# Attention's result added to x by DVE, right behind its normalisation, instead of by POOL

## The chip, the cores and the metric

The kernel runs on 1 core of a Trainium2 chip. The metric is device time in microseconds (us); before the change it is 925.31 us, the median of 3 runs (925.09 to 928.49). The engines are PE (matmuls and transposes), DVE (vector), ACT (activations and copies), POOL (GpSimd, which here also issues the indirect DMAs) and SP, whose queue issues the plain DMAs.

## The reference

x holds 2048 tokens (32 sequences of 64) of 256 channels in float32, ctx has the same shape. Four layers are applied, each to the layer norm of x and added to x. The third one is what the change touches:

```python
x = x + _L0_xattn_ref(_layernorm(x), ctx, ctx, ...)   # retention
x = x + _L0_ffn_ref(_layernorm(x), ...)               # 16 experts, top 6
x = x + _L1_xattn_ref(_layernorm(x), ctx, ctx)        # 16 heads of 16, causal softmax
x = x + _L1_ffn_ref(_layernorm(x), ...)               # shared + 16 experts, top 4
```

## The kernel before

Tokens are cut into NT = 16 tiles of 128 rows (two sequences each); x lies in SBUF as x[128, 16, 256], float32. Four tiles make a block. Each engine has its own list of instructions, and semaphores order them against each other; nothing is scheduled at run time.

The second attention layer is one loop, i = 0 to 17, written out on each engine, with the tiles staggered:

- PE: scores of tile i (L1547, two banks of PSUM), transposes of the normalised x for tile i+1 (L1236), the product of probabilities and values for tile i-2 (L1576, 32 small matmuls), transposes of the probabilities of tile i-1 (L1589).
- DVE: for tile i the scale and mask (L1150, from PSUM) and the row maxima (L1154), which release POOL by smax_ready; for tile i-2 the reciprocal (L1159) and the normalisation (L1161) of the attention's result into onorm[:, (i-2) % 2], which counts att_norm. In iterations 1 to 9 it then adds two partial sums of the first expert layer to a later tile of x (take_sums, L1129 and L1130: two SBUF inputs, 128x256 float32) and takes that tile's statistics. From i = 3 on it takes the statistics of tile i-3 for the fourth layer's norm (tile_stats, L832 and L838). Then comes work for the fourth layer's router by stages (low: L858; router_shift, router_softmax with L883, router_choose with L915).
- POOL: for tile t the shift, scores minus maxima in SBUF (L598, 128x1024), then the add of tile t-2 to x (add_attention, L587), which counts att_added. At t = 5 and 6 split_slab follows (L583, the low part of the shared expert's weights); at t = 3, 6, 7, 10, 11 and 15 a norm_scale stands ahead of the shift (four small instructions, L505 to L513). At t = 14 and 15 send_rows follows, 8 indirect DMAs each (L558). Behind the loop come the adds of tiles 14 and 15, norm_scale(3, 3), split_slab(2) and send_rows for blocks 1 to 3, 48 indirect DMAs, which the last expert layer needs.
- ACT: copies PSUM to SBUF (L761, L729, L625), takes the exponentials (L769) and normalises x (L644).
- SP: loads keys and sums; once att_added has reached 16 it loads the last layer's expert weights.

DVE waits for att_added in two places: at L1160, before onorm's buffer is written again, and at L1167, before the statistics of tile i-3. PE and ACT wait for att_norm.

Of the kernel before, what the change touches and what calls it, by code (L numbers as in the profile page):

```python
# [27 lines left out]
ALU = mybir.AluOpType  # L28
# [6 lines left out]
NT = TOK // P  # L35
# [39 lines left out]
def retention_mixture_layers(nc, x_d, ctxT_d, keys_d, vals_d, wh_d, wg_d, wo_d, gamma_d, beta_d, router_d,  # L75
# [5 lines left out]
    with ExitStack() as ctx:  # L81
        def sb(name, shape, dt=F32):
            return ctx.enter_context(nc.sbuf_tensor(name, shape, dt))

        def sem(name):
            return ctx.enter_context(nc.semaphore(name))


        x = sb("x", [P, NT, D])
# [80 lines left out]
        onorm = sb("onorm", [P, 2, D])  # L170
# [70 lines left out]
        def stage_of(j, i):  # L241

            return i - TPB * j - ROUTE_FROM
# [30 lines left out]
        def pair_bank(t):  # L274
# [12 lines left out]
            for n in ("var_ready", "rstd_ready", "xn_ready", "tr_done", "tr_evac"))  # L287
# [18 lines left out]
            pT_evac, pv_done, att_added = (sem(n) for n in (  # L306
                "first_keys_in", "s_done", "s_evac", "smax_ready", "shifted",
                "probs_ready", "pT_done", "pT_evac", "pv_done", "att_added"))
# [6 lines left out]
        att_norm, pads_ready, last_done, last_evac = (  # L315
            sem(n) for n in ("att_norm", "pads_ready", "last_done", "last_evac"))
# [24 lines left out]
        def at_least(eng, semaphore, value):  # L341

            if not isinstance(value, int) or value > 0:
                eng.wait_ge(semaphore, value)
# [147 lines left out]
        def _(pool):  # L492
# [8 lines left out]
            def norm_scale(ln, j):  # L501

                t = slice(TPB * j, TPB * (j + 1))
                pool.wait_ge(var_ready[ln], j + 1)
                chain(pool.tensor_scalar(var_eps[:, ln, t], mean_var[:, ln, t, 1], LN_EPS, None, ALU.add))  # L505
                if ln == 0:
                    pool.tensor_tensor(rstd[:, ln, t], var_eps[:, ln, t], minus_half[:, t], ALU.pow) \
                        .then_inc(rstd_ready[ln], 1)
                else:
                    below = offset[:, ln - 1, t]  # L510
                    pool.tensor_scalar(below, mean_var[:, ln, t, 0], -1.0, None, ALU.mult)
                    chain(pool.tensor_tensor(rstd[:, ln, t], var_eps[:, ln, t], minus_half[:, t], ALU.pow))
                    pool.tensor_tensor(below, below, rstd[:, ln, t], ALU.mult).then_inc(rstd_ready[ln], 1)  # L513
# [39 lines left out]
            def send_rows(ln, j, first, last):  # L553
                layer = ln // 2
                pool.wait_ge(idx_ready, nth(ln, j))
                for t in range(TPB * j + first, TPB * j + last):
                    for k in range(TOPK[layer]):
                        pool.indirect_dma_start(  # L558
                            region_d[layer], bass.IndirectOffsetOnAxis(ap=place_idx[:, t, k:k + 1], axis=0),
                            row_buf[:, t, :], None).then_inc(rows_out[j], 16)  # L560
# [19 lines left out]
            def split_slab(m):  # L580
                hi, lo = slab_halves(m)
                pool.wait_ge(slab_hi, m + 1)
                pool.tensor_tensor(lo, w_raw[:, m, :], hi.bitcast(F32), ALU.subtract).then_inc(slab_split, 1)  # L583

            def add_attention(t):
                pool.wait_ge(att_norm, t + 1)
                pool.tensor_tensor(x[:, t, :], x[:, t, :], onorm[:, t % 2], ALU.add).then_inc(att_added, 1)  # L587

            for t in range(NT):
                if t in (3, 6, 10):  # L590
                    norm_scale(2, (t + 2) // TPB)
                if t >= ROUTE_FROM and (t - ROUTE_FROM) % TPB == 0:
                    norm_scale(3, (t - ROUTE_FROM) // TPB)

                pool.wait_ge(smax_ready, t + 1)
                sc = probs[:, t % 2].rearrange("p (h k) -> p h k", h=HEADS)
                mx = smax[:, t % 2].unsqueeze(2).broadcast_to([P, HEADS, S])
                pool.tensor_tensor(sc, sc, mx, ALU.subtract).then_inc(shifted, 1)  # L598
                if t >= 2:
                    add_attention(t - 2)  # L600
                if t in (5, 6):
                    split_slab(t - 5)
                if t >= NT - 2:
                    send_rows(3, 0, 2 * (t - NT + 2), 2 * (t - NT + 2) + 2)
            for t in range(NT - 2, NT):
                add_attention(t)
            norm_scale(3, NBLK - 1)
            split_slab(2)
            for j in range(1, NBLK):
# [202 lines left out]
        def _(dve):  # L812
            count = [0]

            def chain(ins):

                count[0] += 1
                ins.then_inc(dve_chain, 1)
                dve.wait_ge(dve_chain, count[0])
# [35 lines left out]
            def low(ln, t):  # L855
                dve.wait_ge(tr_hi, TPB * (ln // 2) + t + 1)
                (hi, lo), cols = halves(ln, t // TPB), slice(P * (t % TPB), P * (t % TPB + 1))
                dve.tensor_tensor(lo[:, :, cols], tr_bank(ln, t).rearrange("p (k n) -> p k n", k=DK),  # L858
                                  hi[:, :, cols].bitcast(F32), ALU.subtract).then_inc(tr_evac[ln], 1)
# [77 lines left out]
            def row_places(ln, j):  # L937

                dve.wait_ge(place_done, nth(ln, j))
                own = mask[:, TPB * j:TPB * (j + 1)]  # L940
                chain(dve.tensor_tensor(placed[:], place_at(ln, j), own, ALU.mult))
                for t in range(TPB):
                    last = dve.max(place_top[:, t, :], placed[:, t, :])
                chain(last)
                dve.tensor_scalar(place_idx[:, TPB * j:TPB * (j + 1)], place_top[:], -1.0, None,
                                  ALU.add).then_inc(idx_ready, 1)
# [18 lines left out]
            for n in range(RH * NBLK):  # L965
                hd, j = n // NBLK, n % NBLK
# [17 lines left out]
            for i in range(NT + 3):  # L984
                if 1 <= i <= NT:
                    j = i - 1
# [12 lines left out]
                if i >= 3:  # L999
                    j = i - 3  # L1000
# [135 lines left out]
            def heads(t):  # L1136
                return probs[:, t % 2].rearrange("p (h k) -> p h k", h=HEADS)

            for i in range(NT + 2):
                stages = [(j, stage_of(j, i)) for j in range(NBLK - 1)]  # L1140
                for j, m in stages:
                    if m == 6:
                        row_places(3, j)
                    if m in (1, 2):
                        low(3, TPB * j + 2 * (m - 1))
                if i < NT:
                    dve.wait_ge(s_done, i + 1)
                    at_least(dve, pT_done, i - 1)
                    src = psum[:, 4 + 2 * (i % 2):6 + 2 * (i % 2), :].rearrange("p k (h s) -> p (k h) s", s=S)
                    dve.scalar_tensor_tensor(out=heads(i), in0=src, scalar=HD ** -0.5,  # L1150
                                             in1=floor[:].unsqueeze(1).broadcast_to([P, HEADS, S]),
                                             op0=ALU.mult, op1=ALU.max).then_inc(s_evac, 1)
                    dve.wait_ge(s_evac, i + 1)
                    dve.tensor_reduce(smax[:, i % 2], heads(i), AX, ALU.max).then_inc(smax_ready, 1)  # L1154
                if i >= 2:
                    j = i - 2
                    dve.wait_ge(pv_done, j + 1)
                    o = bank[1][:, 0:PAIRS * VW].rearrange("p (h w) -> p h w", w=HD + 1)
                    chain(dve.reciprocal(orec[:, j % 2], o[:, :, HD]))  # L1159
                    at_least(dve, att_added, j - 1)  # L1160
                    dve.tensor_tensor(onorm[:, j % 2].rearrange("p (h d) -> p h d", d=HD), o[:, :, 0:HD],  # L1161
                                      orec[:, j % 2].unsqueeze(2).broadcast_to([P, HEADS, HD]),
                                      ALU.mult).then_inc(att_norm, 1)
                for t in TAKEN.get(i, ()):
                    take_sums(t)
                if i >= 3:
                    dve.wait_ge(att_added, i - 2)  # L1167
                    tile_stats(3, i - 3)
                for j, m in stages:
                    if m in (1, 2):  # L1170
                        low(3, TPB * j + 2 * (m - 1) + 1)
                    if m == 3:
                        router_shift(3, j)
                    if m == 4:
                        router_softmax(3, j)
                        router_groups(3, j)
                    if m == 5:
                        router_choose(3, j)
                        router_norm(3, j)
# [616 lines left out]
```

## Time and profile before

| | before |
|---|---|
| median of 3 runs | 925.31 us |
| profiled execution | 927.17 us in all, span 925.3 us |
| mean granted clock of TensorE | 0.928 |
| PE busy | 795.1 us, 86% |
| DVE busy | 481.5 us, 52% |
| ACT busy | 315.1 us, 34% |
| POOL busy | 516.1 us, 56% |
| POOL's 16 adds of the attention (L587) | from 488.5 to 623.1 us |

The span runs from the first to the last instruction; all times in the rows are us from its start, from that one execution. The busy shares are averages over stages that have different limits, so the stretch from about 464 to 690 us is to be read by itself. "Idle before" in the timeline is time in which the engine did nothing ahead of the instruction, with what ended it.

### The profile page before, as it was taken

The page shows a single profiled execution, that of the slowest core. Times are in us where ns is not written, and L with a number is a line of the kernel's source. Part 1 is how long each engine was busy: PE and PEld are TensorE (multiplying, and loading weights), DVE is VectorE, ACT ScalarE, POOL GpSimd, SP SyncE. Part 2 cuts the span into 40 slices and gives each one's busy share as a digit, 9 for nine tenths or more (in the row PEclk, how much of TensorE's full clock was granted, in tenths as well). Part 3 has the DMA queues.
Part 4 walks back from the last instruction along what each step waited for, and adds up shares of the span by engine and source line. Part 5 has one row for each costly group of instructions (what it writes and reads, how often), then busy time and mean ns, then how long its engine had stood idle before and what let it go on. Part 6 is the DMA issues. An engine that isn't in the chain of part 4 may idle for free.

```text
span 925.3 us, 17234 instructions
## 1 busy us (share of the span) xinstructions
PE 795.1 (86%) x4397; PEld 588.1 (64%) x4417; DVE 481.5 (52%) x1333; ACT 315.1 (34%) x681; POOL 516.1 (56%) x495
## 2 busy tenths in 40 slices
PE   6877788999699999999966777769798999999980
PEld 3565667788477777777723445558675777777760
DVE  5365655776344444444446977635633444444434
ACT  4134354544133333333333435235221333333330
POOL 2166547777066666666633734567762666666660
PEclk9988889999799999999997979959999999999995
DMA  9900038797366776667589633219743666766658
GB/s 321 329 29 23 24 136 285 268 329 279 116 108 106 106 111 106 106 109 109 81 239 379 237 121 134 85 65 390 287 166 74 106 109 105 113 105 105 108 74 284
DMA packets 120715, 147.25 MB, mean 159 GB/s; under 512 B 34992, under 2 KB 105136, under 8 KB 118064
## 3 DMA queue, kind: packets, MB, share of 16 engines
q1 hardware_dynamic: 90192, 104.33, 36.1%
q0 software_dynamic: 30432, 41.83, 25.6%
q8 instruction: 42, 0.69, 0.3%
q14 instruction: 49, 0.40, 0.1%
HBM read 95.61 MB, written 58.49 MB: 167 GB/s over the span
## 4 chain that ended last, share of the span: by engine, by line
PE 50%; POOL 7%; DVE 7%; DMA 4%; issue 4%; SPq 2%; ACT 0%; POOLq 0%; DVEq 0%
PE psum L1491 22%; PE psum L1510 15%; POOL region L558 6%; PE psum L1482 4%; PE psum L1500 4%; PE psum L1547 2%; PE psum L1576 1%; DMA sums<-w_raw,meta 1%; DVE work L1150 1%; DVE x L1129 1%; DMA arena<-in_keys 1%; DMA arena<-last 1%; DMA last<-w_raw,meta 1%; DVE stats L832 1%; DVE smax L1154 1%
## 5 line engine op out<-in xcount | busy, mean ns | idle before, releaser
L1491 PE MATMUL psum<-arena,w_raw 128*128 x664 | 227.6, 466 | 1.6 <-DVE w_raw L1112 1.0
L576 POOL DMA_INDIRECT sums<-w_raw,meta x87 | 135.3, 1556 | 91.5 <-ACT w_raw L748 75.3
L616 POOL DMA_INDIRECT last<-w_raw,meta x79 | 123.0, 1557 | 90.7 <-DMA last<-w_raw,meta 34.1
L1510 PE MATMUL psum<-arena,w_raw 88*128 x664 | 170.6, 379 | 0.0
L558 POOL DMA_INDIRECT region<-arena,place_idx x136 | 138.3, 1017 | 40.9 <-issue 40.9
L1117 DVE COPY w_raw<-psum 88x256 f32<-88x256 f32 x166 | 69.8, 421 | 163.4 <-PE psum L1500 161.4
L1491 PEld LDWEIGHTS psum<-arena,w_raw 128*128 128x128 f32 x664 | 114.6, 193 | 38.7 <-issue 4.2
L748 ACT ACTIVATE w_raw<-psum,meta 128x256 f32<-128x256 f32 x166 | 78.7, 474 | 126.6 <-PE psum L1510 125.8
L1510 PEld LDWEIGHTS psum<-arena,w_raw 88*128 88x128 f32 x664 | 112.8, 190 | 9.2
L742 ACT ACTIVATE work<-psum 128x176 f32<-128x176 f32 x166 | 52.7, 318 | 170.0 <-PE psum L1491 170.0
L1112 DVE COPY w_raw<-psum 128x256 f32<-128x256 f32 x166 | 70.4, 424 | 73.5 <-PE psum L1482 73.5
L1500 PEld LDWEIGHTS psum<-ident,work 128*88 128x88 f32 x332 | 40.2, 122 | 46.6 <-issue 28.8
L598 POOL TENSOR_TENSOR work<-work,smax 128x1024 f32<-128x1024 f32 x16 | 30.4, 1902 | 69.2 <-DVE smax L1154 69.2
L1482 PE MATMUL psum<-ident,w_raw 128*128 128x128 f32 x332 | 64.5, 276 | 3.9 <-DMA meta<-region 3.5
L1500 PE MATMUL psum<-ident,work 128*88 128x128 f32 x332 | 63.4, 273 | 0.0
L1482 PEld LDWEIGHTS psum<-ident,w_raw 128*128 128x128 f32 x332 | 47.3, 144 | 21.9 <-issue 2.9
L1121 DVE TENSOR_TENSOR work<-work,psum 128x176 f32<-128x176 f32 x166 | 53.7, 324 | 6.7 <-ACT work L742 6.7
L1547 PE MATMUL psum<-arena,q_t 128*64 128x512 f32 x128 | 40.7, 719 | 18.4 <-DMA arena<-in_keys 11.5
L1242 PE MATMUL psum<-x_hi,w_hi 128*128 128x512 f32 x112 | 46.4, 415 | 3.0 <-DVE w_lo L1059 3.0
L1243 PE MATMUL psum<-x_lo,w_hi 128*128 128x512 f32 x112 | 44.8, 400 | 0.0
L1244 PE MATMUL psum<-x_hi,w_lo 128*128 128x512 f32 x112 | 44.7, 399 | 0.0
L1150 DVE SCALAR_TENSOR_TENSOR work<-psum,floor 128x1024 f32<-128x1024 f32 x16 | 19.5, 1219 | 28.3 <-PE psum L1547 28.1
(252 smaller groups left out, 1275.6 us busy)
## 6 DMA issues: line engine op xcount, KB each, us to landing
w_raw<-region SPq DMA_DIRECT2D x166, 128.0 KB
arena<-in_wexp SPq DMA_DIRECT2D x32, 608.0 KB
arena<-in_keys SPq DMA_DIRECT2D x16, 1024.0 KB, 4.9
w_raw<-in_w SPq DMA_DIRECT2D x25, 384.0 KB, 5.0
region<-xn SPq DMA_DIRECT2D x34, 144.0 KB, 1.8
last<-in_pad SPq DMA_DIRECT2D x2, 2176.0 KB, 19.8
arena<-in_vals SPq DMA_DIRECT2D x4, 1088.0 KB, 7.9
arena<-last SPq DMA_DIRECT2D x8, 512.0 KB, 6.6
```

What stands on the lines that cost most here:

```text
L558: pool.indirect_dma_start(region_d[layer], bass.IndirectOffsetOnAxis(ap=place_idx[:, t, k:k + 1], axis=0), row_buf[:, t, :], None).then_in ...
L576: pool.indirect_dma_start(sums_d[i % SUMS], bass.IndirectOffsetOnAxis(ap=meta[:, i % META, 0:1].bitcast(U32), axis=0), ys[:, i % YS, :], N ...
L616: pool.indirect_dma_start(last_d[i % 2], bass.IndirectOffsetOnAxis(ap=meta[:, i % META, 0:1].bitcast(U32), axis=0), ys[:, i % YS, :], None ...
L748: act.activation(ys[:, j % YS], bank[6 + j % 2][:, 0:D], ACT.Copy, scale=meta[:, j % META, 1:2]).then_inc(ey_evac, 1)
L1112: dve.tensor_copy(xTe[:, (i + 1) % 2], bank[(i + 1) % 2][:, 0:D]).then_inc(xt_evac, 1)
L1117: dve.tensor_copy(hTe[0:HALF_HID, j % 2], bank[4 + j % 2][0:HALF_HID, 0:D]).then_inc(eht_evac, 1)
L1121: dve.tensor_tensor(he[:, i % 2], sge[:, i % 2], bank[2 + i % 2][:, HID:2 * HID], ALU.mult).then_inc(eh_ready, 1)
L1482: last = pe.transpose(bank[t % 2][:, P * k:P * (k + 1)], xg[:, t % XG, P * k:P * (k + 1)], ident[:])
L1491: last = pe.matmul(bank[2 + i % 2][:, 0:2 * HID], xTe[:, i % 2, P * k:P * (k + 1)], experts[:, bass.ds(at[i] + 2 * HID * k, 2 * HID)], sta ...
L1500: last = pe.transpose(bank[4 + j % 2][0:HALF_HID, P * k:P * (k + 1)], he[:, j % 2, HALF_HID * k:HALF_HID * (k + 1)], ident[:])
L1510: last = pe.matmul(bank[6 + j % 2][:, 0:D], hTe[0:HALF_HID, j % 2, P * k:P * (k + 1)], experts[0:HALF_HID, bass.ds(at[j] + (2 * DK * HID + ...
L1547: last = pe.matmul(out[q], q_t[:, p, g, q], keys[:, g, b], start=False, stop=True, skip_group_check=True)
```

## The change

The function add_attention and its calls go from POOL's list. DVE does the same add, x[:, j] + onorm, as the instruction behind the normalisation of tile j, and counts att_added there. It waits for att_norm first, its own count from the instruction before. Its wait for att_added ahead of the normalisation goes, since the reader of onorm is now DVE itself. The wait ahead of tile_stats, DVE's last one for att_added and SP's stay.

```diff
-            def add_attention(t):
-                pool.wait_ge(att_norm, t + 1)
-                pool.tensor_tensor(x[:, t, :], x[:, t, :], onorm[:, t % 2], ALU.add).then_inc(att_added, 1)
-
             for t in range(NT):
...
                 pool.tensor_tensor(sc, sc, mx, ALU.subtract).then_inc(shifted, 1)
-                if t >= 2:
-                    add_attention(t - 2)
                 if t in (5, 6):
                     split_slab(t - 5)
                 if t >= NT - 2:
                     send_rows(3, 0, 2 * (t - NT + 2), 2 * (t - NT + 2) + 2)
-            for t in range(NT - 2, NT):
-                add_attention(t)
             norm_scale(3, NBLK - 1)
...
                     chain(dve.reciprocal(orec[:, j % 2], o[:, :, HD]))
-                    at_least(dve, att_added, j - 1)
                     dve.tensor_tensor(onorm[:, j % 2].rearrange("p (h d) -> p h d", d=HD), o[:, :, 0:HD],
                                       orec[:, j % 2].unsqueeze(2).broadcast_to([P, HEADS, HD]),
                                       ALU.mult).then_inc(att_norm, 1)
+                    dve.wait_ge(att_norm, j + 1)
+                    dve.tensor_tensor(x[:, j, :], x[:, j, :], onorm[:, j % 2], ALU.add).then_inc(att_added, 1)
```

## Rows read from the trace of the kernel before

**Rows 1.** The page, part 1: busy us, share of the span, instructions of each engine.

```profile
PE 795.1 (86%) x4397; PEld 588.1 (64%) x4417; DVE 481.5 (52%) x1333; ACT 315.1 (34%) x681; POOL 516.1 (56%) x495
```

**Rows 2.** Chain that ended last, 478 to 560: start, us, engine and line.

```profile
516.23 1.65 DVE x L1129
```

**Rows 3.** Timeline, L1150 of i = 6, 7, 11, 14; in brackets the idle before.

```profile
520.20 1.23 DVE L1150 SCALAR_TENSOR_TENSOR work<-psum,floor 128x1024 f32<-128x1024 f32 x1 [0.25 <-issue]
...
527.43 1.23 DVE L1150 SCALAR_TENSOR_TENSOR work<-psum,floor 128x1024 f32<-128x1024 f32 x1 [0.41 <-PE psum L1547]
...
562.52 1.23 DVE L1150 SCALAR_TENSOR_TENSOR work<-psum,floor 128x1024 f32<-128x1024 f32 x1 [2.93 <-PE psum L1547]
...
587.88 1.22 DVE L1150 SCALAR_TENSOR_TENSOR work<-psum,floor 128x1024 f32<-128x1024 f32 x1 [2.23 <-PE psum L1547]
```

**Rows 4.** Chain that ended last, 590 to 629, with pieces left out.

```profile
590.43 1.90 POOL work L598
...
592.34 0.68 POOL x L587
...
593.20 1.10 POOL region L558
...
622.57 0.42 DVE onorm L1161
...
628.35 1.09 POOL region L558
```

**Rows 5.** Timeline of DVE and POOL in iteration 5, from POOL's shift on.

```profile
515.69 1.90 POOL L598 TENSOR_TENSOR work<-work,smax 128x1024 f32<-128x1024 f32 x1 [3.94 <-DVE smax L1154]
...
516.15 1.72 DVE L1129 TENSOR_TENSOR x<-x,arena 128x256 f32<-128x256 f32 x1
...
517.55 0.92 POOL L587 TENSOR_TENSOR x<-x,onorm 128x256 f32<-128x256 f32 x1
...
517.90 0.84 DVE L1130 TENSOR_TENSOR x<-x,arena 128x256 f32<-128x256 f32 x1
...
518.42 2.00 POOL L583 TENSOR_TENSOR w_lo<-w_raw,w_hi 128x768 fp32r<-128x768 f32 x1
```

**Rows 6.** All instructions of line L1130: duration in ns, min/median/max.

```profile
L1130 DVE TENSOR_TENSOR x<-x,arena x12: 424/836/841, 480.2 to 551.9; 128x256 f32<-128x256 f32 x12
```

**Rows 7.** Timeline, i = 11 (565 to 568) and small DVE products beside POOL, and free.

```profile
565.08 1.90 POOL L598 TENSOR_TENSOR work<-work,smax 128x1024 f32<-128x1024 f32 x1 [3.81 <-DVE smax L1154]
...
565.19 0.42 DVE L1161 TENSOR_TENSOR onorm<-psum,orec 128x256 f32<-128x256 f32 x1
...
566.52 0.54 DVE L883 TENSOR_TENSOR cand<-cwT,zrec 128x64 f32<-128x64 f32 x1
...
574.18 0.49 DVE L915 SCALAR_TENSOR_TENSOR cw<-left,cand 128x64 f32<-128x64 f32 x1
...
598.40 0.25 DVE L883 TENSOR_TENSOR cand<-cwT,zrec 128x64 f32<-128x64 f32 x1
...
613.52 0.23 DVE L915 SCALAR_TENSOR_TENSOR cw<-left,cand 128x64 f32<-128x64 f32 x1
```

**Rows 8.** Timeline, one of POOL's sends in the first expert layer.

```profile
214.81 1.41 POOL L558 DMA_INDIRECT region<-arena,place_idx  x1 [0.30 <-issue]
```

**Rows 9.** Timeline of PE, 576 to 608, pieces of merged matmuls.

```profile
576.54 0.41 PE L1236 MATMUL psum<-ident,arena 128*128 128x128 f32 x2 [1.24 <-DVE x_lo L858]
577.09 1.55 PE L1547 MATMUL psum<-arena,q_t 128*64 128x512 f32 x4
...
579.11 1.98 PE L1547 MATMUL psum<-arena,q_t 128*64 128x512 f32 x4
...
582.18 1.85 PE L1576 MATMUL psum<-arena,work 128*64 128x34 f32 x32
...
585.42 1.08 PE L1547 MATMUL psum<-arena,q_t 128*64 128x512 f32 x4
...
607.92 3.23 PE L1576 MATMUL psum<-arena,work 128*64 128x34 f32 x32 [1.48 <-DVE x_third L858]
```

## The prediction

> **What bounds the kernel now.** I read the totals first, then the chain that ended last over the stretch that the diff touches, then the timeline of DVE and POOL in it, instruction by instruction. The totals only say that no engine is full all the time: PE 86%, DVE 52%, POOL 56% [rows 1]. The edit touches the second attention layer, iterations i = 2 to 17 of its loop, which end with onorm of tile 15 at 622.57 us. The reader is to see three things there.
>
> First, which engine sets the end of an iteration. In iterations 3 to 9 the chain runs largely DVE behind DVE: onorm, the adds of the expert sums (L1129, L1130), statistics, next L1150 [rows 2]. How much is spare shows ahead of L1150: 0.25 us in i = 6, 0.41 us in i = 7, 2.93 us in i = 11, 2.23 us in i = 14 [rows 3]. From i = 11 to the end of i = 12 the chain is DVE again, and PE begins its transposes of 576.54 only behind it [rows 9]. From 590.43 it is POOL: the shift of tile 14, the add of tile 12, eight sends, a norm_scale; then PE and DVE until 622.57, then POOL for norm_scale, split_slab and 48 sends from 628.35 [rows 4].
>
> Second, what POOL's shift does to DVE. L598 takes 1.90 us and starts about 0.1 us ahead of onorm [rows 7], since both follow the maxima of the same iteration. L1129, an add of two SBUF tiles like the one that is moved, is issued at 516.15 and ends at 517.87, 0.28 us behind the end of the shift (517.59); L1130 ends at 518.74, 0.27 us behind the end of POOL's add (518.47) [rows 5]. Alone, an add of this shape is 0.42 us [rows 6]. So a DVE add with two operands in SBUF waits until POOL's tensor instruction is over. The small products show the same: L883 is 0.54 us behind a shift and 0.25 us free; L915 is 0.49 us beside POOL's add and 0.23 us free [rows 7].
>
> The Trainium skill, SBUF — State Buffer, section Who interferes with whom, states this as a lock: a DVE instruction with two SBUF inputs contends with a GpSimd instruction that reads SBUF, and the loser blocks for the whole instruction. It speaks against this change, because the add moves from the engine that holds the lock to the one that waits for it; the trace agrees, with its 0.28 us behind the shift. A reader who left it out and priced the add at its free time would get the third rival's time below.
>
> Third, where POOL has cover. Its adds (0.92 us with DVE's turn in it, 0.68 us alone) stand in idle time nearly everywhere; only the one at 592.34 is in the chain [rows 4, 5].
>
> **The change, part by part.** The add of tile i-2 stands in iteration i. Of DVE's own wait on att_norm the price is the step between two dependent adds, 517.90 - 517.87 = 0.03 us [rows 5].
>
> *Iterations 3, 4, 7, 8, 9.* The new add asks for SBUF where L1129 did, and ends 0.28 us behind the shift. L1129 then runs free, and so does L1130, as POOL's add is gone (0.44 us a step): L1130 ends 0.28 + 0.44 + 0.44 = 1.16 us behind the shift, against 518.74 - 517.59 = 1.15 us before. The wait is the same one with another instruction in it. I put 0.1 us for all five.
>
> *Iterations 5 and 6.* Here POOL has split_slab (L583) behind its add. Now it stands right behind the shift and takes the place at 517.55 that POOL's add had; with its 2.00 us it ends at 519.55. DVE's new add gets its turn before it, but L1129 must wait: it ends at 519.83, L1130 at 520.27, against 518.74: +1.53 us [rows 5]. Of that, 0.25 us are spare ahead of L1150: +1.28 us. In i = 6 +1.53 us again, less 0.41 us by which L1150 waited for PE: after it DVE is 2.4 us late [rows 3]. POOL's norm_scale and PE's scores come 0.87 us earlier here (518.42 - 517.55), which helps nobody, as DVE is now the later one.
>
> *Iteration 10.* The add holds the statistics back by at most what i = 11 shows, 1.65 us, and DVE waits 2.93 us for PE before the next L1150: nothing. Without that cover it would be up to +1.65 us [rows 3].
>
> *Iterations 11 and 12.* No sums are taken here, so only L883 and L915 waited for POOL. onorm of i = 11 ends at 565.61; the new add at 566.98 + 0.28 = 567.26, +1.65 us for all that is behind it, less 0.29 us as L883 comes behind the shift: +1.36 us. In i = 12 the pattern repeats, less 0.26 us for L915: +1.39 us. Both lie on DVE's part of the chain: +2.7 us [rows 7, 9].
>
> *Iterations 13 to 15.* In i = 13 the add again costs DVE up to 1.65 us, in front of a wait of 2.23 us for PE: nothing, but the cover is thin, since PE wants the low half behind it for its logits; +0.5 us at most if it is short. In i = 14 and 15 DVE runs beside POOL's sends and waits for POOL anyway: nothing [rows 3, 4].
>
> *POOL's own queue.* At 592.34 the add leaves the chain. The first send comes 0.17 us behind what is before it, so at 592.50 and not at 593.20: -0.70 us [rows 4]. The add of tile 13 comes behind norm_scale and shift, those of tiles 14 and 15 where POOL has nothing else: nothing. A send took 1.41 us beside a DVE instruction with two SBUF inputs, against 1.10 us of the first one here [rows 4, 8]; three new adds fall among sixteen sends, two of them in the chain: 0 to +0.6 us. I take 0, as each add is short against the pitch of the sends.
>
> *Iterations 16 and 17.* The add waits for no tensor instruction of POOL: 0.42 + 0.03 us. In i = 16 it stands ahead of router_choose and router_norm, which are in the chain: +0.45 us. In i = 17 the last statistics waited for POOL's add, but were ready hardly sooner, behind DVE's own low half, which the new add shifts: +0.42 us. Together +0.87 us.
>
> *Clock.* At 577.09 PE is on its way to the lower of its two levels, 1.2 GHz: four L1547 in 1.55 us, the next four in 1.98 us, against 1.08 us at 2.4 GHz. It had been idle before, and will now be so for 2.7 us more. I take the first four at the lower level, too: +0.4 us. Bounds: both groups at the full clock, -1.4 us; the 32 products of 582.18 also at the lower level (3.23 us, not 1.85 us) with what is beside them, +2 us [rows 9].
>
> *Queues.* Behind DVE's new wait stand L1129, L1130, the statistics and the router; who waits for these is named above. No DMA is moved. SP waits for att_added before it loads the experts of the last layer; that comes some 0.4 us earlier behind onorm of tile 15, and these loads have the time of the 48 sends: nothing.
>
> *Sum.* 0.1 + 2.4 + 2.7 - 0.7 + 0.87 + 0.4 = 5.8 us. The profiled execution has a span of 925.3 us and 927.17 us in all, 0.2% above the median of the runs, 925.31 us. The price lies inside the span, so I add it to the median: 931.1 us. Bounds of the terms: 0 to 3.0 for iterations 5 and 6; 2.0 to 3.0 for 11 and 12; 0 to 0.5 for 13; -0.7 to -0.1 at the sends; -1.4 to +2 for the clock. As ends seldom meet, this case has 927.5 to 934 us.
>
> **Rivals.**
> *Not slower: L1129 gets its turn ahead of L583.* Then iterations 5 and 6 cost nothing, as split_slab can wait. For it: DVE did get a turn between POOL's shift and its add [rows 5]. Against it: that turn went to an instruction that had long waited; L1129 is issued only when the new add has ended, and L1130 lost to POOL in just that place. It decides if DVE's next request is in before POOL's. 5.8 - 2.4 = 3.4 us: 928.7 us, within 0.5%. If PE is also granted the full clock at 577, 1.6 us: 926.9 us.
> *The clock falls for longer.* PE's longer pauses in iterations 5 to 12 let the lower level last over the 32 products of 582.18 and those of the next iteration, 1.4 us each, +2.8 on the sum: 933.9 us. For it: PE was at the lower level behind its pause before 577 and at 607.92; against it: the first time it came back within some 4 us [rows 9].
> *The add is not held.* Were it only its own 0.45 us, iterations 3 to 9 would cost nothing (L1130 gains what the add costs), 5 and 6 up to 0.9, 11 and 12 0.9, the end 0.87, less 0.70: 2.0 us, 927.3 us. L1129's 1.72 us against 0.42 us free speak against it [rows 5, 6].
> *The slack is elsewhere.* If another engine stood right behind DVE at 576, the 2.7 us would shrink. PE had been idle 1.24 us by then, waiting for DVE's low half, so this is in the bounds and not a case [rows 9].
>
> **How the numbers follow.** Forecast case 0.60 (931.1 us); L1129 first 0.14 (928.7); lower clock for longer 0.14 (933.9); not held 0.07 (927.3); 0.05 for a gain beyond all these, which needs the full clock in the groups like that of 607.92 (1.4 us each, two of them in the chain) on top of the first rival. A measurement of this kernel can tell about 0.5% (4.6 us) from no change, so the border lies at 929.9 us, 1.2 us below the forecast. Of the forecast case about 0.7 lies above it, of the clock case nearly all, of the others little: slower 0.58, same 0.38, faster 0.04. The range, 926.8 to 934.8 us, takes in the rivals' own times.
>
> **What would show it.** In the profile after: the new add at 1.6 to 1.7 us in most of iterations 3 to 12, ending 0.28 us behind L598, and near 0.42 us in 16 and 17; L1129 and L1130 at 0.42 us, but L1129 at about 2 us in iterations 5 and 6 beside L583; L1150 of i = 7 some 2.4 us later, PE's transposes of 576.54 some 5.2 us later; the last 48 sends from 634. The forecast is wrong if L1129 is 0.42 us in iterations 5 and 6, if L883 still takes 0.54 us, or if PE's groups between 577 and 623 change by more than 1 us together.

## The result, and the profile after

The changed kernel takes 931.82 us, the median of 19 runs, against 926.27 us of the kernel before in as many: ratio 1.0063, 95% interval 1.0039 to 1.0086. Two more comparisons with unchanged copies gave 1.0047 (1.0022 to 1.0071) and 1.0090 (1.0067 to 1.0113). Over the timed runs with a clock on record the means are 931.1 us (37 runs) and 926.3 us (112 runs), a difference of 4.8 us, with a 95% interval of 3.7 to 6.0 us. It is slower by about half a per cent; 931.1 us was forecast.

| | before | after |
|---|---|---|
| profiled execution: all, span | 927.17 us, 925.3 us | 932.93 us, 931.1 us |
| mean granted clock of TensorE there | 0.928 | 0.929 |
| DVE busy | 481.5 us | 490.1 us |
| POOL busy | 516.1 us | 503.6 us |

The page, part 1, of the kernel after, answers to [rows 1]:

```profile
PE 798.7 (86%) x4417; PEld 587.5 (63%) x4417; DVE 490.1 (53%) x1349; ACT 314.8 (34%) x681; POOL 503.6 (54%) x479
```

POOL lost 16 instructions, DVE gained 16. POOL is busy 12.5 us less, which nobody needed. DVE is busy only 8.6 us more, since L1129 and L1130 got shorter as the new add got long.

In the changed kernel lines have moved: the shift is L594, the new add L1156, the adds of the sums L1121 and L1122, the scale L1142, the low half L850, the router's product L875. Iteration 5 in the timeline of DVE and POOL after, against [rows 5]:

```profile
516.96 1.90 POOL L594 TENSOR_TENSOR work<-work,smax 128x1024 f32<-128x1024 f32 x1 [4.74 <-DVE smax L1146]
518.82 1.99 POOL L583 TENSOR_TENSOR w_lo<-w_raw,w_hi 128x768 fp32r<-128x768 f32 x1
...
517.54 1.61 DVE L1156 TENSOR_TENSOR x<-x,onorm 128x256 f32<-128x256 f32 x1
519.07 2.03 DVE L1121 TENSOR_TENSOR x<-x,arena 128x256 f32<-128x256 f32 x1
521.13 0.42 DVE L1122 TENSOR_TENSOR x<-x,arena 128x256 f32<-128x256 f32 x1
```

The new add ends at 519.15, 0.29 us behind the shift (518.86). Then L1121 waits for split_slab: it ends at 521.10, 0.29 us behind L583 (520.81). L1122 is free. So the first two DVE adds, each with two SBUF operands, end 0.29 us behind the POOL tensor instruction beside them, and the third has none beside it.

Iteration 11, in which DVE adds no sums, against [rows 7]:

```profile
565.82 1.90 POOL L594 TENSOR_TENSOR work<-work,smax 128x1024 f32<-128x1024 f32 x1 [2.14 <-DVE smax L1146]
...
565.94 0.43 DVE L1152 TENSOR_TENSOR onorm<-psum,orec 128x256 f32<-128x256 f32 x1
566.40 1.60 DVE L1156 TENSOR_TENSOR x<-x,onorm 128x256 f32<-128x256 f32 x1
...
568.91 0.22 DVE L875 TENSOR_TENSOR cand<-cwT,zrec 128x64 f32<-128x64 f32 x1
```

The add is 1.60 us for 0.42 us of work, and the router's product behind it has fallen from 0.54 to 0.22 us; the shift is over by then. Over the whole loop 13 of the 16 new adds stand beside a shift. They take 0.79 to 1.61 us, according to how early they are issued, and all 13 end 0.28 or 0.29 us behind the shift. The other three have no tensor instruction of POOL beside them and take 0.42 or 0.43 us.

POOL's part of the chain that ended last, from 590 to 633 us after, with DVE's two adds in it, against [rows 4]:

```profile
594.03 1.90 POOL work L594
596.10 1.10 POOL region L558
...
614.98 0.42 DVE x L1156
...
626.62 0.43 DVE x L1156
...
632.34 1.09 POOL region L558
```

The first send comes 2.07 us behind the start of the shift, before 2.77 us: 0.70 us gained. The two adds at 0.42 and 0.43 us stand where they were expected.

The waits of L1142 (L1150 before), i = 6, 7, 11 and 14, against [rows 3]:

```profile
522.68 1.20 DVE L1142 SCALAR_TENSOR_TENSOR work<-psum,floor 128x1024 f32<-128x1024 f32 x1
...
530.94 1.21 DVE L1142 SCALAR_TENSOR_TENSOR work<-psum,floor 128x1024 f32<-128x1024 f32 x1
...
563.26 1.22 DVE L1142 SCALAR_TENSOR_TENSOR work<-psum,floor 128x1024 f32<-128x1024 f32 x1 [0.61 <-PE psum L1540]
...
591.47 1.22 DVE L1142 SCALAR_TENSOR_TENSOR work<-psum,floor 128x1024 f32<-128x1024 f32 x1 [1.13 <-PE psum L1540]
```

In i = 6 and 7 nothing is idle before them any more: DVE is the bound. In i = 11 and 14 PE still covers what the add cost.

PE's timeline after, against [rows 9]:

```profile
579.97 0.66 PE L1229 MATMUL psum<-ident,arena 128*128 128x128 f32 x2 [1.18 <-DVE x_lo L850]
...
580.99 1.98 PE L1540 MATMUL psum<-arena,q_t 128*64 128x512 f32 x4
...
583.43 1.25 PE L1540 MATMUL psum<-arena,q_t 128*64 128x512 f32 x4
...
585.78 1.85 PE L1569 MATMUL psum<-arena,work 128*64 128x34 f32 x32
```

The first four scores went to the lower level, 1.98 us for 1.55 us, as forecast; the second four came back from it, 1.25 us for 1.98 us, which was not.

**Where the time is.** The whole span scatters by some us from one execution to the next, in code that no kernel here touches. Where DVE ends the step from one L1150 to the next, the step hardly scatters. So three profiles of each kernel are compared by steps. "Stretch" is from L1150 of i = 3 to the first of the 48 sends; the last column is what the prediction had.

| us | before, 3 profiles | after, 3 profiles | mean difference | forecast |
|---|---|---|---|---|
| i = 3 to 5 | 14.90, 14.90, 14.90 | 14.75, 14.74, 14.75 | -0.15 | 0 |
| 5 to 6 | 7.05, 7.06, 7.05 | 8.26, 8.25, 8.25 | +1.20 | +1.28 |
| 6 to 7 | 7.23, 8.09, 8.03 | 8.26, 8.26, 8.26 | +0.48 | +1.12 |
| 7 to 8 | 7.05, 7.05, 7.04 | 6.95, 6.95, 6.94 | -0.10 | 0 |
| 8 to 9 | 12.64, 12.74, 12.74 | 11.63, 11.37, 11.44 | -1.23 | 0 |
| 9 to 11 | 15.40, 13.82, 13.83 | 13.74, 13.74, 13.74 | -0.61 | 0 |
| 11 to 12 | 6.94, 6.94, 6.93 | 8.27, 8.27, 8.28 | +1.34 | +1.36 |
| 12 to 13 | 11.67, 11.64, 11.63 | 13.20, 13.46, 13.39 | +1.70 | +1.39, clock +0.4 |
| 13 to 15 | 13.27, 13.26, 13.27 | 13.27, 13.27, 13.26 | 0 | 0 |
| 15 to first of 48 sends | 33.95, 33.96, 33.94 | 34.34, 34.34, 34.33 | +0.39 | -0.70 + 0.87 |
| stretch | 130.10, 129.46, 129.36 | 132.67, 132.65, 132.64 | +3.0 | +5.8 |

The second and third values come from the timelines of the runs below (before_again, before_third, after_again, after_third). The forecast's 0.1 us for iterations 3, 4, 7, 8 and 9 together is in its total alone. The -0.61 us from 9 to 11 is one slow step, 8.35 us from 10 to 11 in the first profile before; without it the stretch costs 3.5 us.

### The profile page after: what moved, and what is told of

Read it like the earlier page. It is cut to its first block, busy times and chain, and to the rows that moved or that the text cites. A ratio compares the mean times of both kernels' runs of the same rounds, so it can differ in the third digit from the quotient of the medians.

```text
span 931.1 us, 17240 instructions
## 1 busy us (share of the span) xinstructions
PE 798.7 (86%) x4417; PEld 587.5 (63%) x4417; DVE 490.1 (53%) x1349; ACT 314.8 (34%) x681; POOL 503.6 (54%) x479
## 4 chain that ended last, share of the span: by engine, by line
PE 45%; DVE 8%; DMA 8%; POOL 7%; issue 4%; SPq 2%; ACT 0%; POOLq 0%; DVEq 0%
PE psum L1484 20%; PE psum L1503 14%; POOL region L558 6%; DMA last<-w_raw,meta 4%; PE psum L1475 4%; PE psum L1493 4%; DVE x L1156 2%; PE psum L1569 1%; PE psum L1540 1%; DMA sums<-w_raw,meta 1%; DVE smax L1146 1%; DVE work L1142 1%; DMA arena<-in_keys 1%; DMA arena<-last 1%; DVE stats L824 1%
## 5 line engine op out<-in xcount | busy, mean ns | idle before, releaser
L594 POOL TENSOR_TENSOR work<-work,smax 128x1024 f32<-128x1024 f32 x16 | 30.4, 1901 | 74.1 <-DVE smax L1146 74.1
L1569 PE MATMUL psum<-arena,work 128*64 128x34 f32 x512 | 32.4, 235 | 1.7 <-DVE x_third L850 1.5
```

## The experiments

**POOL's split_slab moved away** (splits_at_13), from the changed kernel:

```diff
-                if t in (5, 6):
-                    split_slab(t - 5)
+                if t == 13:
+                    split_slab(0)
+                    split_slab(1)
```

> The changed kernel with POOL's two split_slab calls moved from t = 5 and 6 to t = 13, where nothing of DVE's behind the add has two SBUF inputs. My theory (DVE's instruction behind the new add waits for split_slab): L1121 of i = 5 and 6 falls from 2.03 us to about 0.41 us, L1142 of i = 7 comes 2.2 us earlier relative to i = 5, and the kernel stands 3.4 us above the one before (1.004) instead of 5.8. Rival (only the added DVE time counts, or the clock makes the difference): L1121 is short as well, but i = 5 to 7 keep their pace, since another engine is then the later one, and the time stays at 1.006.

Measured: ratio 1.0002 (0.9973 to 1.0030), below the expected 1.004. Iteration 5 of its timeline, DVE:

```profile
515.96 1.60 DVE L1157 TENSOR_TENSOR x<-x,onorm 128x256 f32<-128x256 f32 x1
517.49 0.41 DVE L1122 TENSOR_TENSOR x<-x,arena 128x256 f32<-128x256 f32 x1
517.94 0.42 DVE L1123 TENSOR_TENSOR x<-x,arena 128x256 f32<-128x256 f32 x1
```

The 2.03 us are 0.41 us, and the steps 5 to 6 and 6 to 7 fall from 8.26 us each to 6.64 and 6.82 us: -3.06 us, more than the 2.2 us that I had expected. The idle time of 0.25 and 0.41 us before L1150 of i = 6 and 7 in [rows 3], which I had deducted, isn't there without split_slab in POOL's queue: nothing is idle before L1143 in either. The wait for split_slab is shown, and the rival that another engine is late as well has fallen. Of the 3.06 us the step from 8 to 9 took back 1.2 us (12.67 us again, with PE granted 0.50 in it), and the stretch is 130.78 us, still 1.1 us above the mean of before. The time went down by more than the stretch, from about +4.8 to 0 us; that is taken up below.

**An operand in PSUM** (psum_operand), from the changed kernel; DVE's waits for att_added and SP's were replaced by those for att_norm:

```diff
                                       orec[:, j % 2].unsqueeze(2).broadcast_to([P, HEADS, HD]),
-                                      ALU.mult).then_inc(att_norm, 1)
-                    dve.wait_ge(att_norm, j + 1)
-                    dve.tensor_tensor(x[:, j, :], x[:, j, :], onorm[:, j % 2], ALU.add).then_inc(att_added, 1)
+                                      ALU.mult)
+                    dve.tensor_tensor(x[:, j, :], x[:, j, :], bank[1][:, 0:D], ALU.add).then_inc(att_norm, 1)
```

> The changed kernel, but the add reads x and the unnormalised result in PSUM (leaves the normalisation out of what is added), so it has one SBUF input; the same number of elements, and att_norm is counted behind it. My theory (the add is held because of its second SBUF input): the add takes 0.42 us in every iteration, also beside POOL's shift; L1120-type adds of the sums wait for the shift in its place; i = 11 and 12 lose 0.3 to 0.4 us each instead of 1.35; iterations 5 and 6 still lose 1.1 each. In all 3.1 us above before (1.003). Rival (the add is late because it needs onorm, or because DVE is slow beside any POOL work): 1.6 us as in the changed kernel, 1.006.

Measured: ratio 0.9984 (0.9954 to 1.0014). The line of the add over all 16 tiles, and then its timeline in i = 5 (the add, then the two adds of the sums, beside shift and split_slab):

```profile
L1155 DVE TENSOR_TENSOR x<-x,psum x16: 408/410/413, 483.0 to 615.9; 128x256 f32<-128x256 f32 x16
```

```profile
510.38 0.41 DVE L1155 TENSOR_TENSOR x<-x,psum 128x256 f32<-128x256 f32 x1
510.71 1.39 DVE L1121 TENSOR_TENSOR x<-x,arena 128x256 f32<-128x256 f32 x1
512.13 1.93 DVE L1122 TENSOR_TENSOR x<-x,arena 128x256 f32<-128x256 f32 x1
```

The same number of elements, the same place beside the shift, one operand in PSUM: 0.41 us in all 16 tiles, and it is the next add with two SBUF operands that waits for the shift, and the one behind that for split_slab. The add still follows the normalisation in DVE's list, so being right behind it isn't what made the add late; an add that does read onorm takes 0.42 us too where no shift is beside it (614.98 us above, and late_splits below). That settles the cause of the 1.6 us. It agrees with the Trainium skill, SBUF — State Buffer, section Who interferes with whom, by which it is the second SBUF input that meets GpSimd's reads. My expected time was over 4 us too high: I had kept L1130's wait for POOL's add in iterations 3 to 9, though that add is gone here; steps 3 to 5 are 0.8 us shorter than before, and 11 to 12 is 6.95 us, since the add only fills the time in which the router's product waited for the shift.

**No add at all** (no_add), from the changed kernel, again with att_norm in the place of att_added:

```diff
-                    dve.wait_ge(att_norm, j + 1)
-                    dve.tensor_tensor(x[:, j, :], x[:, j, :], onorm[:, j % 2], ALU.add).then_inc(att_added, 1)
```

> The add of the attention's result left out on both engines (the result is never added to x; SP and DVE wait for att_norm alone). It shows what POOL's relief is worth without DVE's price. My theory: L1122 of i = 3, 4, 7, 8, 9 no longer waits for POOL's add, -0.43 us each, 2.1 us in all; in i = 5 and 6 it waits for split_slab, +1.5 us net; the sends gain 0.7 us: 1.6 us below before (0.998). Rival (POOL's adds cost only at the sends): -0.7 us and no change of pace in iterations 3 to 9.

Measured: ratio 0.9958 (0.9933 to 0.9983). L1121 and L1122 of i = 6 and of i = 7:

```profile
523.28 1.72 DVE L1121 TENSOR_TENSOR x<-x,arena 128x256 f32<-128x256 f32 x1
525.03 1.93 DVE L1122 TENSOR_TENSOR x<-x,arena 128x256 f32<-128x256 f32 x1
...
531.08 1.72 DVE L1121 TENSOR_TENSOR x<-x,arena 128x256 f32<-128x256 f32 x1
532.84 0.42 DVE L1122 TENSOR_TENSOR x<-x,arena 128x256 f32<-128x256 f32 x1
```

Beside L583 it is now L1122 of i = 6 that waits, 1.93 us. POOL's add had a price in iterations 3 to 9: L1130 waited for it, and the steps 3 to 4, 4 to 5 and 7 to 8 are 0.4 us shorter without it (7.77 for 8.18, 6.30 for 6.72, 6.62 for 7.05). So taking the add from POOL was worth about 0.4 us an iteration there, and the new one on DVE took just that. The rival, by which POOL's adds cost only at the sends, has fallen. The stretch is 127.11 us, 2.5 us below the mean of before, against 1.6 us expected. In it are steps that PE ends: 8 to 9 is 1.3 us shorter (11.40 us), and 12 to 13 is 0.6 us longer (12.29 us) although no add is left there.

**DVE from tile 8 on** (dve_from_tile_8), from the kernel before:

```diff
-                if t >= 2:
+                if 2 <= t < 10:
                     add_attention(t - 2)
...
-            for t in range(NT - 2, NT):
-                add_attention(t)
             norm_scale(3, NBLK - 1)
...
+                    if j >= 8:
+                        dve.wait_ge(att_norm, j + 1)
+                        dve.wait_ge(att_added, j)
+                        dve.tensor_tensor(x[:, j, :], x[:, j, :], onorm[:, j % 2], ALU.add).then_inc(att_added, 1)
```

> Half of the change: POOL adds tiles 0 to 7 as before, DVE adds tiles 8 to 15. My theory: iterations 3 to 9 keep the pace of before, iterations 11 and 12 cost 1.36 us each, the sends gain 0.7 us, iterations 16 and 17 cost 0.87 us: +2.9 us against before (1.003). Rival (all of the cost is in the iterations with split_slab): -0.7 + 0.87, so +0.2 us (1.000). Rival (the clock carries the cost in the later half): over +4 us.

Measured: ratio 1.0043 (1.0016 to 1.0070), so about 4.0 us, with the expected 2.9 us inside the interval and the first rival's 0.2 us outside. Steps up to i = 6 are those of before (7.05 us from 5 to 6), and 11 to 12 is 8.27 us. 12 to 13 is 14.20 us, 1.2 us more than forecast; the granted clock from 569 to 586 us was 0.60, where the same 17 us, from 2 us ahead of the scale of tile 12, had 0.90 in all three profiles before and 0.70, 0.80 and 0.70 in those after. The stretch is 134.69 us, 5.0 us above the mean of before, with 8.38 us from 10 to 11 in it. So the second rival, over 4 us with the clock carrying the cost, isn't excluded. In the profiles this half of the change costs more than the whole, 5.0 us for 3.0 us: its step from 8 to 9 is 12.74 us, as before, so the gain there is missing. The window's line:

```profile
569.00:586.00 17.00, 12.54 (x70) 7.67 (x70) 10.60 (x53) 4.93 (x9) 1.90 (x1) 0.60 0.19 62
```

(us of the window, busy us of PE, weight load, DVE, ACT and POOL, granted clock, DMA share, GB/s.)

**The changed kernel and the one before, twice more** (after_again, after_third, before_again, before_third), without edits.

> The changed kernel once more, unchanged, for a second profile and more timed runs. My theory (port waits in iterations 5, 6, 11 and 12, and 0.9 us at the end) expects the same steps between the starts of L1142 as in its first profile: 8.26 us from i = 5 to 6 and from 6 to 7, 8.27 us from 11 to 12; steps that PE ends (8 to 9, 12 to 13) may differ by 1 us. Time 1.004 to 1.008. Rival (the 1.57 us that the first profile gained from i = 10 to 11 were a chance of the clock): that step goes back to 8.3 us.

> The kernel before, unchanged, as a control of the timing and of how far two profiles of one program differ by stretch. My theory: steps of L1150 that DVE ends (7.05 us from 7 to 8, 6.72 us from 4 to 5, 6.94 us from 11 to 12) agree within 0.1 us; the way to i = 3 and the last expert layer differ by 1 to 3 us. The step from i = 10 to 11, 8.35 us: if it is again 8.3 us, the faster step of all kernels without POOL's add is an effect of the change; if it falls to 6.8 us, it is the clock's scatter. Ratio 1.000 within 0.003.

> The changed kernel a third time, to tell whether its price in the timed runs (4 to 6 us) is larger than in the stretch of the edit in its profiles (2.6 and 3.2 us from i = 3 to the first of the 48 sends). My theory: the steps of DVE are again 8.26, 8.26 and 8.27 us; the stretch 132.6 us within 1 us; the timed runs 1.005 within 0.002, with a mean granted clock of TensorE below that of the kernel before by 0.003 to 0.006. Rival (the whole price is in the stretch and the two profiles had luck): the stretch at 134 to 136 us.

> The kernel before a third time, on the same chip as after_third. My theory: stretch 129.5 to 130.1 us again, its step from i = 8 to 9 at 12.7 us where the changed kernel has 11.4 to 11.6 us (PE's clock gives back 1.1 us there), and from 10 to 11 either 6.7 or 8.35 us. Rival (the difference at i = 8 to 9 is scatter): that step anywhere from 11.4 to 12.7. Ratio 1.000 within 0.003.

Measured: 1.0047 (1.0022 to 1.0071) and 1.0090 (1.0067 to 1.0113) for the changed kernel, 1.0004 (0.9978 to 1.0031) and 1.0019 (0.9994 to 1.0044) for the one before. The 1.0090 lies above the 1.003 to 1.007 expected of after_third, while its stretch, 132.64 us, is the expected one. DVE's steps came again within 0.02 us. One thing was settled, one only in part. The step from i = 10 to 11, 8.35 us in the first profile before and 6.72 and 6.78 us in the others, is scatter: the gain there in the first pair is no effect of the change. The step from 8 to 9 differs each time in the same way: 12.64 to 12.74 us three times before, 11.37 to 11.63 us three times after. That the change causes this is likely, but not shown. The two kernels at the end of this section, pool_under_max and pool_max_mended, have the same instructions up to iteration 13; they took 11.23 and 12.33 us in this step, with PE granted 0.73 and 0.50 in the 5.5 us behind the same pause of 3.25 us. And L1150 of i = 7 in before_again and before_third stood behind a longer wait for PE than in [rows 3], 1.28 and 1.20 us; this is before_again's:

```profile
528.59 1.23 DVE L1150 SCALAR_TENSOR_TENSOR work<-psum,floor 128x1024 f32<-128x1024 f32 x1 [1.28 <-PE psum L1547]
```

So in two of three profiles PE was nearly as late as DVE became by the change, and iteration 6 cost 0.2 us and not 1.0.

**The add at the end of DVE's iteration, split_slab at 13** (late_splits), from the changed kernel, with split_slab as above:

```diff
-                    dve.wait_ge(att_norm, j + 1)
-                    dve.tensor_tensor(x[:, j, :], x[:, j, :], onorm[:, j % 2], ALU.add).then_inc(att_added, 1)
...
                     if m == 5:
                         router_choose(3, j)
                         router_norm(3, j)
+                if i >= 2:
+                    j = i - 2
+                    dve.wait_ge(att_norm, j + 1)
+                    dve.tensor_tensor(x[:, j, :], x[:, j, :], onorm[:, j % 2], ALU.add).then_inc(att_added, 1)
```

> The changed kernel with DVE's add at the end of its iteration instead of right behind onorm, and with split_slab at t = 13. My theory: the add is 0.42 us there, as the shift is over; L1121 waits for the shift in its place in iterations 3 to 9 (step 6.64 us as with split_slab moved alone); the step from i = 11 to 12 falls from 8.27 to 7.4 us, that from 12 to 13 by 1.4 us, and iteration 16 loses nothing: about 2 us below before (0.998). Rival (the place in the iteration does not matter, only which engine does it): as with split_slab moved alone, 1.000 to 1.001.

Measured: ratio 0.9974 (0.9954 to 0.9994), as expected. That is below the change. The interval overlaps that of splits_at_13 (0.9973 to 1.0030), but the stretch, 126.47 us, is 4.3 us below it. The add in iteration 11:

```profile
568.60 0.42 DVE L1175 TENSOR_TENSOR x<-x,onorm 128x256 f32<-128x256 f32 x1
```

0.42 us for 1.60 us, and 0.39 to 0.42 us in all 16 tiles; the step from 11 to 12 is 7.27 us for 8.27 us, that from 12 to 13 11.37 us for about 13.4 us, as the add now stands behind the low half that PE waits for. The same engine does the same add; against splits_at_13 only its place differs, so the rival has fallen.

**POOL's add under DVE's row maximum** (pool_under_max), from the kernel before:

```diff
+                if t >= 3:
+                    pool.wait_ge(s_evac, t + 1)
+                    add_attention(t - 3)
                 pool.wait_ge(smax_ready, t + 1)
...
-                if t >= 2:
-                    add_attention(t - 2)
-                if t in (5, 6):
-                    split_slab(t - 5)
+                if t == 13:
+                    split_slab(0)
+                    split_slab(1)
...
-            for t in range(NT - 2, NT):
+            for t in range(NT - 3, NT):
                 add_attention(t)
```

> From the kernel before: POOL keeps the add, but starts it when L1150 of the next iteration has ended, so that it lies under DVE's row maximum (one SBUF input) and ahead of the shift; split_slab 0 and 1 at t = 13. My theory (what costs time is two SBUF inputs of DVE beside POOL's tensor instructions): L1130 free, 0.42 us; steps of 6.3 us from i = 4 to 7 as without any add; no wait of DVE for split_slab; the add gone from the sends' chain: 5 us below before (0.9945). Rival (POOL's queue gets in the way of the shift): the add delays the shift by 0.3 us or more in each iteration and the gain is under 1 us.

Measured: ratio 1.0016 (0.9989 to 1.0043), a miss. From i = 3 to 15 it took 91.07 us, 4.6 us less than the mean of the three profiles before, about the gain that was expected; but from there to the first of the 48 sends 39.94 us instead of 33.95 us. The statistics of tiles 12 and 13 in its timeline:

```profile
600.03 0.43 DVE L834 BATCH_NORM_STATS2 stats<-x 128x6 f32<-128x256 f32 x1 [7.57 <-POOL x L587]
...
612.76 0.43 DVE L834 BATCH_NORM_STATS2 stats<-x 128x6 f32<-128x256 f32 x1 [4.31 <-POOL x L587]
```

The adds of these two tiles stood behind eight sends each in POOL's queue. Mended (pool_max_mended) with the old place for the adds of tiles 12 and 13:

```diff
-                if t >= 3:
+                if 3 <= t < NT - 1:
                     pool.wait_ge(s_evac, t + 1)
                     add_attention(t - 3)
...
                 if t >= NT - 2:
+                    add_attention(t - 2)
+                if t >= NT - 2:
                     send_rows(3, 0, 2 * (t - NT + 2), 2 * (t - NT + 2) + 2)
-            for t in range(NT - 3, NT):
+            for t in range(NT - 2, NT):
                 add_attention(t)
```

> pool_under_max with its fault mended: there the adds of tiles 12 and 13 stood behind POOL's sends, and DVE's statistics waited 7.57 and 4.31 us for them. Now they come right behind the shifts of t = 14 and 15, as in the kernel before; tiles 0 to 11 are added under DVE's row maximum, split_slab 0 and 1 stay at t = 13. My theory: i = 3 to 15 in 91 us as in pool_under_max (95.5 to 96.2 before), 34 us from there to the first of the 48 sends as before, so 4.8 us below before (0.995). Rival (the gain is given back at the sends whatever stands there, or by a lower clock): 0.999 to 1.001.

Measured: 918.95 us against 925.72 us, ratio 0.9950 (0.9928 to 0.9973), faster than both kernels of this study, and the rival has fallen. (The quotient of the two medians, 0.993, lies outside the interval of the ratio; the profiles bear out the ratio.) The stretch is 125.33 us, 4.3 us below the mean of before. POOL's add and shift in i = 4, and DVE's row maximum and the add of the sums beside them:

```profile
507.40 0.72 POOL L587 TENSOR_TENSOR x<-x,onorm 128x256 f32<-128x256 f32 x1 [3.15 <-DVE work L1154]
508.65 1.90 POOL L601 TENSOR_TENSOR work<-work,smax 128x1024 f32<-128x1024 f32 x1 [0.53 <-DVE smax L1158]
...
507.36 1.22 DVE L1158 TENSOR_REDUCE smax<-work 128x16 f32<-128x1024 f32 x1
...
509.12 1.72 DVE L1133 TENSOR_TENSOR x<-x,arena 128x256 f32<-128x256 f32 x1
```

The add is over at 508.12, under a DVE instruction with one SBUF operand, and delays neither it nor the shift, which waits for the maximum for 0.53 us more. All 16 adds take 0.72 to 0.74 us here.

late_splits and this kernel both move split_slab as well, and no run moves it alone in the kernel before. In this kernel the steps 3 to 4, 4 to 5 and 7 to 8, which had no split_slab before, are 0.4 us shorter (7.76 for 8.18 us from 3 to 4), and that is the add's place; how much of the 1.3 us gained from 6 to 7 is split_slab's isn't told apart.

## Why the forecast came out, and which of its steps did not

- *The add waits for the shift* in iterations 3 to 12: shown, by its end 0.28 or 0.29 us behind the shift in each of them, by 0.41 us with an operand in PSUM, and by 0.42 us behind the shift. The rival "the add is not held" has fallen.
- *Iterations 3, 4, 7, 8 and 9 nearly free* (+0.1 us): the steps changed by -0.07 to -0.10 us where DVE ends them. The term was right, and no_add shows its two halves, 0.4 us gained by POOL's add going and 0.4 us lost by DVE's.
- *Iterations 5 and 6, 2.4 us*: mis-sized. L1121 at 2.03 us beside L583 came as forecast, and so the rival "L1129 gets its turn first" has fallen. But of 1.28 + 1.12 us only 1.20 + 0.48 us are in the steps, because the 0.41 us by which PE was late in i = 7 were 1.2 to 1.3 us in the two other profiles before. This is the first step that missed: a cover read from one execution.
- *Iterations 11 and 12 with the clock, 3.15 us*: 1.34 + 1.70 = 3.04 us. How the clock term is made up was not as forecast: in the first pair the second four scores gave back more than the first four lost (-0.73 and +0.43 us), and the step rose by 1.53 us, of which DVE explains 1.36 us. The 32 products behind them kept their 1.85 us, so the lower clock did not last as its rival had it. Iterations 10, 13, 14 and 15 were covered, as forecast.
- *Sends -0.70 us, iterations 16 and 17 +0.87 us*: 0.70 us gained at the shift's end, the sum +0.39 us instead of +0.17 us. Sends were 0.15 us longer in the first profile, inside the bound; 0.12 us of it is the one send, 1.08 us instead of 0.96 us at 601.32, that began while one of the new adds ran (601.14 to 601.56).
- *The clock at i = 8*: this step was missing. The prediction looked for the clock at 577 us alone. After its pause in iteration 8 PE was granted 0.50 to 0.53 in the next 5.5 us in all three profiles before and 0.69 to 0.70 in all three after, and the step was 1.23 us shorter. The length of the pause doesn't sort them (2.50, 3.65 and 3.66 us before, 3.59, 2.16 and 2.10 us after), so why the clock differs stays open. The windows, from where PE begins again before, and from 0.6 us ahead of that after (from there on, at 545.08, it is 0.69 too):

```profile
541.70:547.20 5.50, 5.11 (x14) 1.31 (x15) 0.50 (x2) 1.81 (x3) 0.00 (x0) 0.53 0.01 3
```

```profile
544.50:550.00 5.50, 4.92 (x17) 1.47 (x17) 1.34 (x4) 1.82 (x4) 0.00 (x0) 0.69 0.01 3
```

- *The sum.* The total of 5.8 us lies beside the measured 5.5 us of the first comparison and the 4.8 us over all runs, but the stretch in the profiles shows 3.0 us: iteration 6 and the clock of i = 8 were missed, both towards too high a price, and something that no profile shows made up for it. That the total came out so near is in part luck. What made up for it stays open. The profiled executions differ by 2.6 us (means of 929.8 and 927.2 us), close to the stretch, so the rest is in timed runs that were not profiled. These point to the clock: the mean granted clock was 0.9277 after (37 runs) and 0.9324 before (112 runs). A line fitted to all timed runs of this study, one level for each kernel and one common slope, gives 6.3 us for each 0.01 of the clock, with 1.8 us of scatter left; by it about 3 of the 4.8 us go with the clock and about 1.9 us do not. That is an association and no proof: the three profiled pairs have the same clock on average (0.930 and 0.929), and outside the stretch they differ by chance only (means of 795.7 and 795.4 us, each scattering by some us), so no place could be named. No experiment held PE's clock fixed.

What the forecast named as what would prove it wrong: neither L1121 at 0.42 us in iterations 5 and 6 nor L883's line at 0.54 us came, and PE's groups between 577 and 623 kept their times within 0.03 us but for the first transposes (+0.25 us) and the two groups of scores (+0.43 and -0.73 us), less than 1 us together. L1142 of i = 7, counted from i = 5, came 2.2 us later in the first pair and 1.4 us in the others, where 2.4 us were forecast; PE's transposes came 3.4 us later instead of 5.2 us, of which 1.4 us had come in ahead of i = 3.

## What to carry to other kernels

Before an elementwise instruction is moved between POOL and DVE, count its SBUF operands and look at what the other engine does at that very time: an add of 0.42 us took 1.6 us beside a 1.90 us shift, and nothing extra once the shift was over or with one operand in PSUM. Read a cover from more than one execution: the 0.41 us of one were 1.2 to 1.3 us in two others. Shortening one queue moves its next instruction forward, and this may be the one that now collides (split_slab, 1.2 us in iteration 5). The place of the add counted for more than its engine: with split_slab moved in both, POOL's add under a DVE reduction was 0.5% faster than the kernel before, and DVE's add at the end of its iteration 0.3%.

## What the runs showed of the hardware that I had not expected

- A higher granted clock went with a gain in one place (0.69 for 0.50 to 0.53 in iteration 8, -1.2 us) and a lower one with a loss in another (0.60 for 0.90, and 14.20 us for 11.65 us, in the step from 12 to 13 of dve_from_tile_8, of which DVE's work explains 1.4 us). The same instructions behind the same pause of 3.25 us were granted 0.73 in pool_under_max and 0.50 in pool_max_mended.
- One program's steps that DVE ends agree within 0.02 us between executions, while the parts ahead of and behind the stretch differ by several us: 795.2, 794.6 and 797.3 us before, 798.4, 798.2 and 789.6 us after. A difference of 3 us could be read from steps here, and not from two spans.
- Where a DVE add waits for a tensor instruction of POOL, POOL's next one starts on time in the profile and is about 0.2 us longer: its add 0.92 us for 0.73 us, and L583 2.00 us (i = 5, before) for 1.82 us (626.35 us, before).
